# Later weight loads held back until x has landed, w_v handled by halves, identity made on the chip

### What is the reference?

```python
xn = layernorm(x)                         # x: 8 x 512 x 512, f32
qkv = xn @ w_qkv.T                        # 512 -> 3 * 512, then 16 heads of 32
q, k, v = split(qkv)                      # q, k turned by cos / sin (lrpe)
y = lightning_attn(q, k, v)               # chunks of 128, decayed state
s = y @ w_proj.T
gate, up = xn @ w_gating[0], xn @ w_gating[1]      # fp8 inputs, 512 -> 2048
f = (gelu(gate) * up) @ w_linear                   # fp8 inputs, 2048 -> 512
out = x + s * silu(f)
```

### What was edited?

SyncE waits for x's fourth tile before it asks for the first piece behind w_v. The two pieces of w_v are loaded, cast and split in two halves each, with a semaphore for the first halves; TensorE still waits for both halves. The identity is no longer loaded: GpSimd makes it with an iota and a comparison with zero.

```diff
@@ -42,6 +42,8 @@
 
 Q, K, V = 0, 1, 2
 LINEAR, QKV, PROJ = 100, 200, 300
+FIRST = [QKV + 2 * V, QKV + 2 * V + 1]
+HALVES = [slice(0, PIECE // 2), slice(PIECE // 2, PIECE)]
 
 
 
@@ -49,10 +51,10 @@
 
 ORDER = {
     "sp": (
-        "xload.0 identload.0 xload.1 load.204 xload.2 load.205 xload.3 load.0 load.202 load.1 load.2 load.200 "
-        "decload.0 maskload.0 load.100 load.3 load.4 load.201 load.5 load.6 load.101 load.203 load.7 load.8 "
-        "load.102 load.103 load.9 load.104 load.10 load.11 load.12 load.300 load.13 load.105 load.301 "
-        "load.106 load.14 load.15 load.107 store.0 store.1 store.2 store.3 "
+        "xload.0 xload.1 load.204 xload.2 load.205 xload.3 load.0 load.202 load.1 load.2 load.200 decload.0 "
+        "maskload.0 load.100 load.3 load.4 load.201 load.5 load.6 load.101 load.203 load.7 load.8 load.102 "
+        "load.103 load.9 load.104 load.10 load.11 load.12 load.300 load.13 load.105 load.301 load.106 load.14 "
+        "load.15 load.107 store.0 store.1 store.2 store.3 "
     ),
     "pe": (
         "warm.0 xt.0 warm.1 xt.1 warm.2 va.0 xt.2 va.1 v.0 xt.3 v.1 v.2 ffn.0 k.0 ffn.1 q.0 k.1 q.1 ffn.2 q.2 "
@@ -108,7 +110,7 @@
 STATE_DONE = (2, 6, 10)
 
 
-def build(nc, x, w_qkv, w_proj, theta, w_gating, w_linear, ident_d, mask_d, qdec_d, kdec_d, half_d, out):
+def build(nc, x, w_qkv, w_proj, theta, w_gating, w_linear, mask_d, qdec_d, kdec_d, half_d, out):
     ctx = ExitStack()
     with ctx:
         def sb(name, shape, dt):
@@ -191,9 +193,10 @@
         kt_ps = [kv_ps, y_ps]
 
         x_in = [sem(f"x_in{t}") for t in range(C)]
-        th_in, ident_in, mask_in, dec_in, half_in = (
-            sem("th_in"), sem("ident_in"), sem("mask_in"), sem("dec_in"), sem("half_in"))
+        th_in, mask_in, dec_in, half_in = sem("th_in"), sem("mask_in"), sem("dec_in"), sem("half_in")
+        diagonal, ident_ready = sem("diagonal"), sem("ident_ready")
         piece_in = [sem(f"piece_in{r}") for r in range(RING)]
+        half_piece_in = [sem(f"half_piece_in{n}") for n in range(len(FIRST))]
         stored = sem("stored")
 
         zeros, const, pos_ready, angle, tables, decayed = (
@@ -294,8 +297,6 @@
             for kind, n in steps("sp"):
                 if kind == "xload":
                     sp.dma_start(xin[:, n, :], x[0, n * P:(n + 1) * P, :]).then_inc(x_in[n], 16)
-                if kind == "identload":
-                    sp.dma_start(ident[:, :], ident_d).then_inc(ident_in, 16)
                 if kind == "decload":
                     sp.dma_start(qdec[:, :, :], qdec_d).then_inc(dec_in, 16)
                     sp.dma_start(kdec[:, :, :], kdec_d).then_inc(dec_in, 16)
@@ -303,6 +304,9 @@
                     sp.dma_start(mask[:, :], mask_d).then_inc(mask_in, 16)
                 if kind == "load":
                     i = LOADS.index(n)
+                    if i == len(FIRST):
+
+                        sp.wait_ge(x_in[C - 1], 16)
                     if i >= RING:
 
                         sp.wait_ge(*released(LOADS[i - RING]))
@@ -312,7 +316,12 @@
                         src = w_qkv[n - QKV]
                     else:
                         src = w_gating[n] if n < LINEAR else w_linear[n - LINEAR]
-                    sp.dma_start(ring[:, i % RING, :], src).then_inc(piece_in[i % RING], 16)
+                    if n in FIRST:
+
+                        sp.dma_start(ring[:, i % RING, 0:PIECE // 2], src[:, 0:PIECE // 2]).then_inc(half_piece_in[FIRST.index(n)], 16)
+                        sp.dma_start(ring[:, i % RING, PIECE // 2:PIECE], src[:, PIECE // 2:PIECE]).then_inc(piece_in[i % RING], 16)
+                    else:
+                        sp.dma_start(ring[:, i % RING, :], src).then_inc(piece_in[i % RING], 16)
                 if kind == "store":
                     for i, cols in enumerate(columns_out(n)):
                         sp.wait_ge(res_ready, n + i + 1)
@@ -324,6 +333,9 @@
         def _(pool):
             nc.gpsimd.memset(expo[:, :], -0.5).then_inc(ln_expo, 1)
             nc.gpsimd.iota(pos[:, :], [[1, CH + 1]], base=0, channel_multiplier=0).then_inc(pos_ready, 1)
+            nc.gpsimd.iota(ident[:, :].bitcast(I32), [[1, P]], base=0, channel_multiplier=-1).then_inc(diagonal, 1)
+            pool.wait_ge(diagonal, 1)
+            nc.gpsimd.tensor_scalar(ident[:, :], ident[:, :].bitcast(I32), 0, None, ALU.is_equal).then_inc(ident_ready, 1)
             pool.wait_ge(ln_expo, 1)
             for kind, n in steps("pool"):
                 if kind == "rstd":
@@ -354,7 +366,12 @@
                     act.wait_ge(xt_done, n + 1)
                     nc.scalar.activation(x_hi[:, :, n * P:(n + 1) * P], x_ps[n].rearrange("p (k n) -> p k n", k=KB), ACT.Copy
                                          ).then_inc(xh_ready, 1)
-                if kind == "w_high":
+                if kind == "w_high" and n in FIRST:
+                    slot, count = slot_of(n)
+                    for part, (arrived, units) in zip(HALVES, ((half_piece_in[FIRST.index(n)], 16), (piece_in[slot], count))):
+                        act.wait_ge(arrived, units)
+                        nc.scalar.activation(split_of(n)[0][:, part], ring[:, slot, part], ACT.Copy).then_inc(wh_ready[n - QKV], 1)
+                elif kind == "w_high":
                     slot, count = slot_of(n)
                     act.wait_ge(piece_in[slot], count)
                     if n == PROJ:
@@ -466,7 +483,14 @@
                     ps = x_ps[n].rearrange("p (k n) -> p k n", k=KB)
                     nc.vector.tensor_tensor(x_lo[:, :, n * P:(n + 1) * P], ps, x_hi[:, :, n * P:(n + 1) * P].bitcast(F32), ALU.subtract
                                             ).then_inc(xl_ready, 1)
-                if kind == "w_low":
+                if kind == "w_low" and n in FIRST:
+                    slot, _ = slot_of(n)
+                    high, low = split_of(n)
+                    for i, part in enumerate(HALVES):
+                        dve.wait_ge(wh_ready[n - QKV], i + 1)
+                        ins = nc.vector.tensor_tensor(low[:, part], ring[:, slot, part], high[:, part].bitcast(F32), ALU.subtract)
+                    ins.then_inc(low_ready, 1)
+                elif kind == "w_low":
                     slot, _ = slot_of(n)
                     if n >= PROJ:
                         dve.wait_ge(wp_hi_ready, n - PROJ + 1)
@@ -581,7 +605,7 @@
                         nc.tensor.matmul(gate_ps[:, :], zero[:, 0:P], zero[:, :], start=True, stop=True)
                 if kind == "xt":
                     if n == 0:
-                        pe.wait_ge(ident_in, 16)
+                        pe.wait_ge(ident_ready, 1)
                     pe.wait_ge(xn_ready, n + 1)
                     for kb in range(KB):
                         ins = nc.tensor.transpose(x_ps[n][:, kb * P:(kb + 1) * P], xn[:, n, kb * P:(kb + 1) * P], ident[:, :])
@@ -604,7 +628,7 @@
                     halves = (0,) if kind == "va" else (1,) if n in SPLIT else (0, 1)
                     pieces = [QKV + 2 * V + half for half in halves]
                     for piece in pieces:
-                        pe.wait_ge(wh_ready[piece - QKV], 1)
+                        pe.wait_ge(wh_ready[piece - QKV], len(HALVES))
                     pe.wait_ge(xl_ready, C if JOBS[0][0] != "v" else n + 1)
                     ps, done = bank_of("v", n)
                     first, size = halves[0] * DIM // 2, len(halves) * DIM // 2
@@ -723,7 +747,7 @@
     kdec = np.exp(sg[:, :, None] * (idx - MID)).astype(np.float32)
     half = np.exp(-sg * MID).astype(np.float32)
     mask = np.where(idx[None, :] >= idx[:, None], -1, 0).astype(np.int32)
-    return {"ident": np.eye(P, dtype=np.float32), "mask": mask, "qdec": qdec, "kdec": kdec, "half": half}
+    return {"mask": mask, "qdec": qdec, "kdec": kdec, "half": half}
 
 
 def laid_out(L0_attn_w_qkv, L0_attn_w_proj, L0_attn_theta, L0_ffn_w_gating, L0_ffn_w_linear):
```

### Where does the old version spend its time?

One profiled execution on the slowest core, in us unless ns is written; L12 is line 12 of the kernel. 1 busy time (PEld: TensorE's weight loads), 2 busy tenths in 40 slices (PEclk: granted clock), 3 DMA queues, 4 the chain that ended last, 5 costly groups with the idle time before them and its releaser, 6 DMA issues.

```text
span 125.1 us, 3032 instructions; the slowest of 8 cores (121.9 to 125.1 us)
## 1 busy us (share of the span) xinstructions
PE 118.8 (95%) x1257; PEld 78.8 (63%) x1257; DVE 92.1 (74%) x193; ACT 62.7 (50%) x107; POOL 4.6 (4%) x10
## 2 busy tenths in 40 slices
PE   6996799999999999999999999999999999999991
PEld 2343599676885677685756857565677647447491
DVE  1471889999999699997899898799799422024943
ACT  4013466498401930654599675879756503033030
POOL 1110440000000000000000000000000000000000
PEclk9999999999999999999999999999999999999999
DMA  3999999778369997798985500000000000000332
GB/s 76 173 267 295 318 339 256 294 229 311 102 225 266 414 341 246 250 190 267 366 325 153 235 0 5 5 0 0 8 5 0 5 0 0 0 5 0 137 115 84
DMA packets 6781, 19.73 MB, mean 158 GB/s; under 512 B 1008, under 2 KB 1520, under 8 KB 6768
## 3 DMA queue, kind: packets, MB, share of 16 engines
q1 hardware_dynamic: 6480, 19.53, 49.6%
q10 hardware_dynamic: 288, 0.00, 0.1%
HBM read 18.49 MB, written 1.05 MB: 156 GB/s over the span
## 4 chain that ended last, share of the span: by engine, by line
PE 82%; DMA 8%; DVE 3%; issue 1%; SPq 1%; POOL 1%; ACT 0%; DVEq 0%
PE s_ps L600 13%; PE gate_ps L630 11%; PE up_ps L630 10%; DMA xin<-in_x 8%; PE s_ps L711 6%; PE gate_ps L697 6%; PE up_ps L697 6%; PE s_ps L643 5%; PE s_ps L617 4%; PE s_ps L685 3%; PE kv_ps L617 2%; PE s_ps L677 2%; PE y_ps L711 2%; PE kv_ps L600 2%; PE y_ps L600 2%; PE kv_ps L666 2%
## 5 line engine op out<-in xcount | busy, mean ns | idle before, releaser
L630 PE MATMUL gate_ps<-x,wg 128*128 128x512 fp8e4 x64 | 16.6, 381 | 0.1
L630 PE MATMUL up_ps<-x,wg 128*128 128x512 fp8e4 x64 | 16.4, 379 | 0.0
L392 ACT ACTIVATE up<-up_ps 128x512 bf16<-128x512 f32 x16 | 9.5, 596 | 11.3 <-PE up_ps L630 11.3
L392 ACT ACTIVATE gate<-gate_ps 128x512 bf16<-128x512 f32 x16 | 9.5, 594 | 8.7 <-PE gate_ps L630 8.5
L551 DVE SCALAR_TENSOR_TENSOR g<-tanh,ffn 128x512 bf16<-128x512 bf16 x4 | 2.8, 692 | 13.3 <-ACT tanh L414 13.3
L504 DVE TENSOR_TENSOR st<-s_ps,mask 128x512 int32<-128x512 int32 x16 | 10.5, 685 | 1.0 <-PE s_ps L643 1.0
L630 PEld LDWEIGHTS up_ps<-x,wg 128*128 128x128 f16 x64 | 6.3, 98 | 7.5
L480 DVE TENSOR_SCALAR wg<-ring 128x1024 f16<-128x1024 f32 x16 | 10.9, 686 | 0.0
L581 PE MATMUL gate_ps<-zero 128*128 128x512 bf16 x29 | 9.2, 479 | 1.2 <-DVE zero L420 1.2
L395 ACT ACTIVATE gate<-gate 128x512 bf16<-128x512 bf16 x16 | 10.1, 631 | 0.1
L401 ACT ACTIVATE act<-up 128x512 f16<-128x512 bf16 x16 | 9.7, 626 | 0.5 <-DVE up L545 0.5
(11 more groups left out here) (133 smaller groups left out, 221.3 us busy)
## 6 DMA issues: line engine op xcount, KB each, us to landing
ring<-in_w_gating SPq DMA_DIRECT2D x16, 512.0 KB, 6.3
ring<-in_w_linear SPq DMA_DIRECT2D x8, 512.0 KB, 7.6
ring<-in_w_qkv SPq DMA_DIRECT2D x6, 512.0 KB, 8.4
xin<-in_x SPq DMA_DIRECT2D x4, 256.0 KB, 6.4
ring<-in_w_proj SPq DMA_DIRECT2D x2, 512.0 KB, 9.0
out<-res SPq DMA_DIRECT2D x3, 256.0 KB, 2.0
qdec<-in_qdec SPq DMA_DIRECT2D x1, 256.0 KB, 6.1
kdec<-in_kdec SPq DMA_DIRECT2D x1, 256.0 KB, 8.3
```

The lines of the kernel that those rows point to most:

```text
L392: nc.scalar.activation(buf[:, n % GU_RING, :], ps[:, :], ACT.Copy, scale=1.0 / F8).then_inc(ready, 1)
L630: ins = nc.tensor.matmul(ps[:, :], wg8[:, n, i, kb, :], x8[:, :, kb, :], start=kb == 0, stop=kb == KB - 1)
```

### How long did it take before?

| | before |
|---|---|
| time, median of 3 runs | 125.11 us (124.9 to 125.45) |
| profiled execution | 126.87 us |
| its span, slowest core (others from 121.9) | 125.1 us |
| TensorE busy | 118.8 us (95%) |
| VectorE busy | 92.1 us (74%) |
| ScalarE busy | 62.7 us (50%) |
| GpSimd busy | 4.6 us (4%) |
| granted TensorE clock | 1.0 |
| moved by DMA | 19.73 MB, mean 158 GB/s |

### Faster or slower?

Run time went up by 1.2%.

The changed kernel took 127.51 us (median of five runs) against 125.45 us for the kernel before in the same comparison. The ratio is 1.0124, with a 95% interval of 1.0085 to 1.0163: slower by 1.2%.

A forecast was written before the change was run, and what follows sets the result against it. The prediction took the arrival of x and w_v, not TensorE, to bound the kernel around the change. It summed 2.1 us won less 0.7 us given back to 1.4 us, so 125.1 to 123.7 us, range 122.4 to 125.3 us.

The forecast's parts named there:

- The kernel is bound by the arrival of x and w_v: Around the change, the kernel was said to wait for x and w_v to land, not for TensorE.
- 2.1 us to be won: TensorE's idle time after its last filler matmul, 0.67 us, plus 1.46 us between 12 and 24 us, taken as winnable.
- the whole net gain of the forecast: For the whole kernel, 2.1 us won less 0.7 us given back: 1.4 us, from 125.1 to 123.7 us.
- The third tile and w_v come about 2 us earlier: At x's and w_v's loads: with later pieces held behind x's fourth tile, both were expected about 2 us earlier.
- 0.7 us are given back: On ScalarE before the first feed-forward matmul: later k piece delays fourth tile's evacuation and fp8 casts, costing 0.7 us.
- After 24 us TensorE is full, so time won reaches the end: Behind 24 us TensorE has no idle time, so time won earlier should shorten the whole run.
- about 0.5 us off the way from w_v's landing to the first v matmul: Between w_v's landing and the first v matmul: half casts were to save about 0.5 us.
- only takes an early transfer away: At the early loads: identity made by idle GpSimd removes one transfer; no time was given for it.
- The other side: Pieces behind the gate land after 21 us; DMA hole of about 2 us stays: 126 us; slower by over 0.5%: 0.12.

### Why was the prediction wrong?

**The main cause.** SyncE's wait on x's fourth tile, ahead of all weight loads behind w_v, made the kernel slower; the rest of the change (w_v by halves, the identity made on the chip) made it faster. With the wait taken out the kernel took 124.4 us, 1.1% less than before; with the wait alone added to the kernel before it took 127.89 us, 1.6% more; with both it is the measured 127.51 us, 1.2% more. So the wait costs 127.5 - 124.4 = 3.1 us in the changed kernel (2.4 points of the ratio to the kernel before, or 3.0 us). In the kernel before, the same wait costs 1.6%, about 2 us, so the parts do not simply add up.

It holds the first weight piece of k back, whose cast is in ScalarE's queue ahead of the fourth tile's evacuation. In the same core with and without the wait that cast starts at 17.23 and 14.71 us, the sine tables at 22.24 and 20.79 us, the cast of q's first piece at 26.80 and 25.34 us, and with the wait TensorE then stands 0.83 us (1.0 to 1.3 us on six of the seven others). With only the k cast moved behind the fourth tile's evacuation and fp8 casts, the kernel took 126.31 us: a little under half of the loss came back. In that kernel VectorE then stood 0.9 to 2.9 us on every core for the decay table, which is asked for behind the held-back pieces; this fits the rest of the loss, but no run separated it. With the first feed-forward piece and the k piece asked for ahead of the wait, the wait did nothing: 124.61 us.

The slowest cores of the two profiled executions, with and without the wait, have spans of 125.2 and 122.7 us. The third feed-forward job starts at 37.3 and 35.4 us on them, which is 1.9 of the 2.5 us; the stretch behind it, 87.9 against 87.3 us, has the rest, and its cause stays open.

**"The kernel is bound by the arrival of x and w_v", with 2.1 us to be won: read on one core.** The 2.1 us were TensorE's idle time on the slowest core of one execution that took 126.87 us, while the timed runs took 124.9 to 125.45 us. That core had 1.46 us of idle TensorE between 12 and 24 us; the seven others had 0.03 to 0.76 us. So the size was that of a straggler. The direction was right: halves and identity, without the wait, took 1.1% off, which is 1.4 us, the whole net gain of the forecast. The forecast had most of it from another place, from holding the later pieces back, so that equality is chance.

**"The third tile and w_v come about 2 us earlier": failed.** This step named what the wait was to win. Landing times, in the mean of eight cores of one execution each:

| us | third tile | fourth tile | first piece of w_v | second piece of w_v |
|---|---|---|---|---|
| before | 10.22 | 12.58 | 9.35 | 11.73 |
| changed | 9.22 | 11.40 | 8.41 | 10.79 |
| changed, no wait | 9.17 | 11.91 | 8.48 | 10.95 |
| identity alone | 8.86 | 11.87 | 8.16 | 10.35 |
| wait alone | 9.63 | 11.60 | 8.73 | 10.96 |

The change brought about 1 us and not 2, and it stays when the wait is taken out: the wait gave the third tile nothing and w_v 0.1 to 0.2 us. The fourth tile landed 0.5 us earlier with the wait, but VectorE, busy with the tiles ahead, started its statistics at 12.8 us with the wait and at 12.7 us without it. In the kernel before, the wait alone has the landings 0.6 to 1.0 us earlier (0.3 to 0.8 us without that kernel's straggler), in single executions; its time was 1.6% longer all the same. By the Trainium skill ("DMA: Bandwidth & Descriptors", section "Queues, rings and completion order") descriptors are consumed in ring order on each DMA engine, though a later one may finish before an earlier one; the third tile's unchanged landing agrees, at 9.2 us with and without the wait.

**"0.7 us are given back": right mechanism, wrong size and wrong end.** This is the term that decided the sign. The k piece was cast at 17 to 19 us on seven cores, as forecast. But its delay was followed only to the fp8 casts and the first feed-forward job, where the wait cost 0.4 us in the mean (21.0 against 20.6 us). It runs on: evacuation, low part, angles, sine tables, gate evacuation, GELU, and then the q piece's cast. From the first to the third feed-forward job the kernel took 15.7 us with the wait and 14.4 us without it, in the mean of eight cores. The cost of the wait was 3.1 us and not 0.7.

**"After 24 us TensorE is full, so time won reaches the end": failed with the wait in place.** A full TensorE does not say how much slack the parallel chain has. On a typical core of before the q piece's cast ended at 27.41 us and TensorE used it at 27.70 us: 0.3 us of slack. TensorE could come earlier by no more than that, unless ScalarE and VectorE came earlier too; the wait made them later. Without the wait they came earlier, TensorE was full between 24 and 36 us on every core, and the gain did reach the end.

**Halves and identity.** The halves were to take about 0.5 us off the way from w_v's landing to the first v matmul. From the landing of w_v's first piece to the end of its cast it took 1.08 us on most cores before and 0.65 us with the halves, so the size was about right there; alone the halves gave 0.42% (interval 0.06% to 0.79%), 0.5 us. That the identity made by GpSimd "only takes an early transfer away" was right as a description, but it had no price in the sum: without the transfer and its 0.42 us of issue ahead of x's second tile, that tile landed at 4.8 instead of 6.2 us and the third at 8.9 instead of 10.2 us. The measured 0.37% for it alone is not clear of noise (interval from -0.81% to +0.06%). The Trainium skill ("Perfetto Trace Analysis", section "DMA Optimizations") says that splitting a transfer may let some of the work start sooner. The trace agrees: with the halves alone the first half of w_v's first piece landed at 7.5 us and the second at 9.2 us, in the mean of eight cores.

**The other side.** The rival named was a hole in the DMA stream that is never made up, with pieces landing after 21 us, fp8 casts that end after 24 us, and a time of 126 us. The time went its way and past it. Of its signs one came: q's first piece landed at 22.8 to 25.3 us on the eight cores. The fp8 casts did not end after 24 us, since the k piece landed by 19 us and the first feed-forward job started by 22.0 us on every core. The loss came behind that job.

### What carries over to other kernels?

Before a wait is put in front of a DMA stream, list what the first held-back transfers feed, in the order of each engine's queue: an item late by 2.5 us holds all behind it in an in-order queue, also work that doesn't need it. If the urgent transfers are asked for first already, holding the rest back may win them little (here 0 to 0.5 us in the changed kernel), and leaves a hole that has to be made up later. Read an idle time on more than the slowest core, and compare the profiled execution's time with the timed median, before it is taken for the gain.

### What did the runs show of the hardware?

- Later transfers in flight slowed the earlier ones of the same queue little: the third tile of x landed at 9.2 us in the mean, the fourth at 11.4 and 11.9 us, with 175 to 177 GB/s and with 207 to 238 GB/s moved per core in the first 12 us.
- One transfer of 64 KB in front is not free: the issue alone took 0.42 us, and without it x's second tile landed at 4.8 instead of 6.2 us in the mean of eight cores.
- GpSimd made the 128x128 identity in 0.23 us (iota) and 0.54 us (comparison), done by 2 us, long before the first transpose at 6.8 us.
- In one execution of the kernel before, the start of the third tile's statistics spreads over 8.9 to 12.1 us between the cores. The spans spread alike: 121.9 us on the earliest of these cores and 125.1 us on the latest.
